# The end of a graph layer as one pipeline over groups of four tiles

### Which function is being tuned?

```python
for n in range(2):                       # layer 0
    A = top_p_attention(Xa, W1, W2, W3)
    Xf = R @ Xf
    Xa = A @ Xa
    Z = Z + Xf @ U1[n].T + Xa @ U2[n].T
h = X + Z
x = layernorm(x + layernorm(h) * ln_g + ln_b)

hp = (x @ W).reshape(n, H, FH)           # layer 1, H = 4, FH = 32
s = einsum('nhf,hf->hn', hp, a[:, :FH])
d = einsum('nhf,hf->hn', hp, a[:, FH:])
# softmax over the neighbours of leaky_relu(s_i + d_j), sum of hp_j, elu
```

### What was edited?

`beside_places` takes the place of `further_neighbours` and the division beside `unresolved_first`: it adds the U products of xf1 and xf2 to z there and stores z into the left half of `zx_dram`, whose right half got x at the kernel's start. `turn_state` gathers both halves in the new order on GpSimd ahead of its loop in `full_rows` and adds `ln_b` to x. `finish_layer0` gathers Xa in the new order and runs over eight groups of four tiles: transpose, U product, sum with the gathered state and row sums, inner norm, outer norm, transpose, W product with the eight score columns appended to W (W times the score vectors, computed once), store. The sum of z and x is in z from the start, as before. `hp` is loaded back inside the first block of `a1`, and its rows are D + 8 wide, not D + 4. `list_rest` comes after, and loads the column numbers only where it has work.

```diff
...
+            sp.wait_ge(z_added, 2 * GROUPS)
+            sp.dma_start(node_view(zx_dram)[:, :, 0:D], z[:, :, :]).then_inc(z_stored, 16)
...
+        def tensor(pe):
+            def turn(g):
+                if g >= 2:
+                    pe.wait_ge(turned_sb, g - 1)
+                if g == GROUPS:
+                    pe.wait_ge(divided, 1)
+                for a in range(4):
+                    t = 4 * (g % GROUPS) + a
+                    src = xf1[:, t, 0:D] if g < GROUPS else xf2[:, t, :]
+                    last = nc.tensor.transpose(turn_ps[g % 2][:, a * P:(a + 1) * P], src, ident[:, :])
+                last.then_inc(turn_done, 1)
+            turn(0)
+            for g in range(2 * GROUPS):
+                if g + 1 < 2 * GROUPS:
+                    turn(g + 1)
+                pe.wait_ge(turned_sb, g + 1)
+                if g >= 2:
+                    pe.wait_ge(z_added, g - 1)
+                for a in range(4):
+                    last = nc.tensor.matmul(out_ps[g % 2][:, a, :], turned[g % 2][:, a * P:(a + 1) * P],
+                                            u1_t[g // GROUPS], start=True, stop=True)
+                last.then_inc(multiplied, 1)
...
         def vector(dve):
             V = nc.vector
+            V.tensor_tensor(xf2[:, :, :], xf2[:, :, :], xf1[:, :, 0:D], ALU.add)
             V.tensor_copy(own_f[:, :], perm[:, 0:1])
             V.drain()
+            V.tensor_tensor(xf2[:, :, :], xf2[:, :, :], rdeg[:, :].unsqueeze(2).to_broadcast([P, T, D]), ALU.mult
+                            ).then_inc(divided, 1)
+            for g in range(2 * GROUPS):
+                if g == GROUPS:
+                    V.drain()
+                part = z[:, 4 * (g % GROUPS):4 * (g % GROUPS) + 4, :]
+                dve.wait_ge(multiplied, g + 1)
+                V.tensor_tensor(part, part, out_ps[g % 2][:, :, :], ALU.add).then_inc(z_added, 1)
             dve.wait_ge(numbered, 16)
...
+def turn_state(nc, zx_dram, perm, zx, ln_b):
+    def parts(new_sem):
+        gathered = new_sem("ts_gathered")
+        def gpsimd(pool):
+            for t in range(T):
+                pool.indirect_dma_start(zx[:, t, :], None, zx_dram,
+                                        bass.IndirectOffsetOnAxis(ap=perm[:, t:t + 1].bitcast(U32), axis=0)
+                                        ).then_inc(gathered, 16)
+            pool.wait_ge(gathered, 16 * T)
+            nc.gpsimd.tensor_tensor(zx[:, :, D:2 * D], zx[:, :, D:2 * D], ln_b.to_broadcast([P, T, D]), ALU.add)
+        return gpsimd
...
+def finish_layer0(nc, xa_dram, perm, ident, u2_t, zx, ln_g, z, l1_w, a_cols, hp_dram):
...
+            for g in range(GROUPS):
+                sp.wait_ge(hp_ready, g + 1)
+                sp.dma_start(node_view(hp_dram)[:, 4 * g:4 * g + 4, :], hp[:, 4 * g:4 * g + 4, :]
+                             ).then_inc(hp_stored, 16)
...
+        @block.gpsimd
+        def _(pool):
+            for t in range(T):
+                pool.indirect_dma_start(xa[:, t, :], None, xa_dram,
+                                        bass.IndirectOffsetOnAxis(ap=perm[:, t:t + 1].bitcast(U32), axis=0)
+                                        ).then_inc(gathered[t // 4], 16)
...
+            def turn_xa(g):
+                pe.wait_ge(gathered[g], 64)
+                if g >= 2:
+                    pe.wait_ge(xa_t_ready, g - 1)
+                for a, t in enumerate(tiles(g)):
+                    last = nc.tensor.transpose(xa_ps[g % 2][:, a * P:(a + 1) * P], xa[:, t, :], ident[:, :])
+                last.then_inc(xa_turned, 1)
+            def apply_u(g):
+                pe.wait_ge(xa_t_ready, g + 1)
+                if g >= 2:
+                    pe.wait_ge(mean1_ready, g - 1)
+                for a in range(4):
+                    last = nc.tensor.matmul(u_ps[g % 2][:, a, :], xa_t[g % 2][:, a * P:(a + 1) * P], u2_t,
+                                            start=True, stop=True)
+                last.then_inc(u_done, 1)
+            def turn_z(g):
+                pe.wait_ge(z_ready, g + 1)
+                if g >= 1:
+                    pe.wait_ge(z_t_ready, g)
+                for a, t in enumerate(tiles(g)):
+                    last = nc.tensor.transpose(z_ps[:, a * P:(a + 1) * P], z[:, t, :], ident[:, :])
+                last.then_inc(z_turned, 1)
+            def apply_w(g):
+                pe.wait_ge(z_t_ready, g + 1)
+                if g >= 1:
+                    pe.wait_ge(hp_ready, g)
+                for a in range(4):
+                    last = nc.tensor.matmul(hp_ps[:, a, 0:HP], z_t[g % 2][:, a * P:(a + 1) * P], w_all[:, :],
+                                            start=True, stop=True)
+                last.then_inc(hp_done, 1)
...
+            for g in range(GROUPS + 2):
+                if g + 1 < GROUPS:
+                    turn_xa(g + 1)
+                    apply_u(g + 1)
+                if g >= 2:
+                    turn_z(g - 2)
+                    apply_w(g - 2)
...
+            def deviation(g, mean_ready, mean, square, var, squared, dev, dev_ready):
+                act.wait_ge(mean_ready, g + 1)
+                for a, t in enumerate(tiles(g)):
+                    last = nc.scalar.activation(square[:, a, :], z[:, t, :], ACT.Square, bias=mean[:, t:t + 1],
+                                                accum_out=var[:, t:t + 1])
+                last.then_inc(squared, 1)
+                act.wait_ge(squared, g + 1)
+                nc.scalar.activation(four(dev, g), four(var, g), ACT.Sqrt, scale=1.0 / D, bias=eps[:, :]
+                                     ).then_inc(dev_ready, 1)
...
+            copy_xa(0)
+            for g in range(GROUPS + 2):
+                if g + 1 < GROUPS:
+                    copy_xa(g + 1)
+                if g < GROUPS:
+                    deviation(g, mean1_ready, mean1, square1, var1, squared1, dev1, dev1_ready)
+                if 0 <= g - 1 < GROUPS:
+                    deviation(g - 1, mean2_ready, mean2, square2, var2, squared2, dev2, dev2_ready)
+                if g >= 2:
+                    copy_z(g - 2)
+                    take_hp(g - 2)
...
+            def add_product(g):
+                dve.wait_ge(u_done, g + 1)
+                for a, t in enumerate(tiles(g)):
+                    V.scalar_tensor_tensor(out=z[:, t, :], in0=u_ps[g % 2][:, a, :], scalar=1.0, in1=zx[:, t, 0:D],
+                                           op0=ALU.mult, op1=ALU.add, accum_out=sum1[:, t:t + 1])
+                V.drain()
+                V.tensor_scalar(four(mean1, g), four(sum1, g), -1.0 / D, None, ALU.mult).then_inc(mean1_ready, 1)
+            def norm_inner(g):
+                dve.wait_ge(dev1_ready, g + 1)
+                V.reciprocal(four(dev1, g), four(dev1, g))
+                for t in tiles(g):
+                    V.scalar_tensor_tensor(out=z[:, t, :], in0=z[:, t, :], scalar=mean1[:, t:t + 1], in1=ln_g,
+                                           op0=ALU.add, op1=ALU.mult)
+                V.drain()
+                for t in tiles(g):
+                    V.scalar_tensor_tensor(out=z[:, t, :], in0=z[:, t, :], scalar=dev1[:, t:t + 1],
+                                           in1=zx[:, t, D:2 * D], op0=ALU.mult, op1=ALU.add,
+                                           accum_out=sum2[:, t:t + 1])
+                V.drain()
+                V.tensor_scalar(four(mean2, g), four(sum2, g), -1.0 / D, None, ALU.mult).then_inc(mean2_ready, 1)
+            def norm_outer(g):
+                dve.wait_ge(dev2_ready, g + 1)
+                V.reciprocal(four(dev2, g), four(dev2, g))
+                V.drain()
+                for t in tiles(g):
+                    V.tensor_scalar(z[:, t, :], z[:, t, :], mean2[:, t:t + 1], dev2[:, t:t + 1],
+                                           ALU.add, ALU.mult)
+                V.drain()
+                V.engine_nop().then_inc(z_ready, 1)
+            for g in range(GROUPS + 2):
+                if g < GROUPS:
+                    add_product(g)
+                if 0 <= g - 1 < GROUPS:
+                    norm_inner(g - 1)
+                if g >= 2:
+                    norm_outer(g - 2)
...
@@ planned_attention @@
+        if own_load is not None:
+            @block.sync
+            def _(sp):
+                sp.dma_start(*own_load).then_inc(own_loaded, 16)
...
+            if own_load is not None:
+                dve.wait_ge(own_loaded, 16)
             own_scores(V, own_score)
...
@@ list_rest @@
-            sp.dma_start(number[:, :], columns.partition_broadcast(P)).then_inc(tile_loaded, 16)
...
@@ full_rows @@
+            if_any(start)(pool)
+            if side_gpsimd is not None:
+                side_gpsimd(pool)
+            if_any(lambda pool: tile_loop(pool, body))(pool)
...
@@ program @@
+                    @block.sync
+                    def _(sp):
+                        sp.dma_start(node_view(zx_dram)[:, :, D:2 * D], rows[:, :, 0:D]).then_inc(x_stored, 16)
+                        sp.wait_ge(x_stored, 16)
...
```

(146 more changed lines are left out.)

120 lines of the change are left out of this document (54 added, 66 removed).

### What does the profiler show before the change?

One profiled execution on the slowest core, in us unless ns is written; L12 is line 12 of the kernel. 1 busy time (PEld: TensorE's weight loads), 2 busy tenths in 40 slices (PEclk: granted clock), 3 DMA queues, 4 the chain that ended last, 5 costly groups with the idle time before them and its releaser, 6 DMA issues. The chain is left out here.

```text
span 3192.2 us, 39726 instructions
## 1 busy us (share of the span) xinstructions
PE 1819.1 (57%) x12781; PEld 1510.0 (47%) x12781; DVE 2207.2 (69%) x5788; ACT 1312.1 (41%) x1934; POOL 1307.7 (41%) x817
## 2 busy tenths in 40 slices
PE   4787678888888689999999971222114010211100
PEld 4787446666666368878878860022114010211100
DVE  4888678878887288888888863788853434746533
ACT  2333268888887166676677640111002000100100
POOL 0000048766876146666665455011110227054273
PEclk9999889999998899999999985566557555555655
DMA  8999400000000132223322220000002111031110
GB/s 314 423 424 424 168 2 5 5 5 5 8 6 5 29 102 93 93 91 93 93 91 92 93 84 12 0 2 2 1 3 80 45 48 50 7 117 53 37 48 27
DMA packets 88727, 261.47 MB, mean 82 GB/s; under 512 B 21408, under 2 KB 48608, under 8 KB 75840
## 3 DMA queue, kind: packets, MB, share of 16 engines
q1 hardware_dynamic: 72640, 232.76, 20.3%
q0 software_dynamic: 15872, 26.12, 3.0%
HBM read 241.36 MB, written 17.47 MB: 81 GB/s over the span
## 5 line engine op out<-in xcount | busy, mean ns | idle before, releaser
L1254 POOL TENSOR_TENSOR l_prob<-l_prob,l_logit 128x1024 f32<-128x1024 f32 x256 | 599.3, 2361 | 591.2 <-ACT l_logit L1274 585.9
L1377 PE MATMUL l_acc_ps<-rows,l_turned 128*128 128x129 f32 x4096 | 572.7, 287 | 50.1 <-ACT l_turned L1283 50.0
L1377 PEld LDWEIGHTS l_acc_ps<-rows,l_turned 128*128 128x128 f32 x4096 | 527.2, 201 | 66.2 <-ACT l_turned L1283 66.2
L1430 DVE MAX8 l_cand<-l_logit 128x8 f32<-128x128 f32 x2048 | 402.3, 276 | 9.4 <-ACT l_logit L1266 4.0
L1283 ACT ACTIVATE l_turned<-l_turn_ps 128x512 f32<-128x512 f32 x512 | 300.7, 602 | 261.1 <-PE l_turn_ps L1366 260.8
L1366 PE MATMUL l_turn_ps<-unit_matrix,l_prob 128*128 128x128 f32 x2048 | 319.8, 286 | 80.5 <-POOL l_prob L1254 77.1
L1366 PEld LDWEIGHTS l_turn_ps<-unit_matrix,l_prob 128*128 128x128 f32 x2048 | 245.4, 147 | 156.8 <-POOL l_prob L1254 111.2
L167 PE MATMUL nb_r_ps<-rows,nb_adj_t 128*128 128x129 f32 x2048 | 254.2, 288 | 103.5 <-DMA nb_adj_t<-adj_tiles 103.5
L1293 ACT ACTIVATE l_prob<-l_logit,l_neg_top 128x1024 f32<-128x1024 f32 x256 | 292.9, 1149 | 19.0 <-DVE l_neg_top L1438 19.0
L167 PEld LDWEIGHTS nb_r_ps<-rows,nb_adj_t 128*128 128x128 f32 x2048 | 249.0, 203 | 108.5 <-issue 55.9
L1353 PE MATMUL l_logit_ps<-k_t,q_t 64*128 64x512 f32 x1024 | 275.0, 636 | 11.1 <-ACT l_logit L1266 8.1
(11 more groups left out here) (325 smaller groups left out, 3042.5 us busy)
## 6 DMA issues: line engine op xcount, KB each, us to landing
adj_rows<-adj SPq DMA_DIRECT2D x32, 2048.0 KB, 19.2
nb_adj_t<-adj_tiles SPq DMA_DIRECT2D x64, 1024.0 KB, 14.8
l_adj_t<-adj_tiles SPq DMA_DIRECT2D x128, 512.0 KB, 3.9
xa_dram<-l_out_tile SPq DMA_DIRECT2D x64, 64.0 KB, 3.7
kv_dram<-kv SPq DMA_DIRECT2D x1, 4096.0 KB, 12.4
hp_dram<-hp SPq DMA_DIRECT2D x1, 2112.0 KB, 9.6
o_number<-columns SPq DMA_DIRECT2D x1, 2048.0 KB, 10.8
pl_number<-columns SPq DMA_DIRECT2D x1, 2048.0 KB, 7.9
```

Source lines behind the costliest of these rows:

```text
L1254: nc.gpsimd.tensor_tensor(p[:, wide(c)], p[:, wide(c)], mask[:, wide(c)], ALU.mult).then_inc(kept_ready, 1)
L1377: last = nc.tensor.matmul(acc_ps[:, :], turned[g % 2][:, a * P:(a + 1) * P], rows[:, 4 * g + a, :], start=(g == 0 and a == 0), stop=(g == ...
L1430: V.max(cand[:, s * G8:(s + 1) * G8], logit[t % 3][:, s * SEG:(s + 1) * SEG])
```

### What were the times without the change?

| what | us |
|---|---|
| median of three runs (3190.47 to 3196.48) | 3194.76 |
| the profiled execution, its time | 3193.93 |
| the profiled execution, its span | 3192.2 |
| scatter of the last `full_rows` tile, start | 2389.45 |
| U products, start and end | 2404.43 to 2440.32 |
| two layer norms, start and end | 2462.52 to 2514.17 |
| W product and scores, start and end | 2572.91 to 2606.20 |
| first gather of layer 1's attention | 2617.60 |
| read-out of an accumulator, ScalarE and VectorE | 0.18 and 0.08 |
| mean granted TensorE clock, share of full | 0.791 |

### What did the forecast say?

The prediction took no engine but whole-array stages in sequence as the bound: 224 us become a 99 us pipeline, 125 us gained, 22 given back, net 103, giving 3092 us, range 3068 to 3116.

### What happened to the run time?

The kernel now needs 3.8% less time.

The kernel takes 3074.38 us (median of four runs, 3072.35 to 3074.68) against 3194.93 us in the same comparison: ratio 0.9624, 95% interval 0.9607 to 0.964, 120.6 us less. The forecast was 3092 us.

A forecast was written before the change was run, and what follows sets the result against it.

The forecast's parts named there:

- That the stages lie one behind another: Xa's reload to layer 1's first gather: no engine bounds it, whole-array stages follow each other, 224 us on the path.
- The pipeline's 99 us: One pipeline from Xa's gathers to layer 1's first gather takes 99 us instead of 224, a gain of 125 us.
- The eight groups and the draining of the last: In the pipeline: 8 x 8.7 us = 70 us, then some 11 us through both norms and the W product.
- ScalarE's pace: In the pipeline ScalarE is slowest, at 8.7 us per group with waits for TensorE's last two products; VectorE about 7.
- 4 + 7 = 11: At the pipeline's end: 4 us for last store and block end, 7 us for the rest listing and entry.
- The reload of hp: At layer 1's start: loading hp back hides behind the first neighbour gathers, adding nothing.
- The store of x: At the kernel's start: it stands alone, about 9 us plus 2 for its block given back.
- The products beside the listing: Two U products, some 22 us, move beside the listing stage, which ends on the scatter's DMA; 3 us allowed.
- GpSimd's add holds VectorE up: Before GpSimd's first tile: gathers of z and x fit idle time, but its 4096-wide add costs 8 us.
- The way to end slower: In the pipeline: groups hardly overlap, some 25 us each, 240 us against 224, giving 3211 us; slower's chance 0.02.

### Why was the prediction right, and which term was off?

**The main cause.** The kernel got 120.6 us faster because the stretch from the last scatter of the recomputation to layer 1's first gather fell from 228.2 to 89.5 us. There the kernel had run stages one after another over all 32 tiles: reload, U products, two norms, store, row gather, W product, scores, store. Three runs that each took one part of the change back priced its parts. With the gathers of state and x behind the recomputation, and no longer in GpSimd's idle time in it, the kernel took 3121.65 us against 3074.38, 47 us more. With the U products of xf1 and xf2 and the store of z as stages of their own, no longer beside the listing's scatter, it took 3110.68 us, 36 us more. With every engine going through all groups in one step before the next, it took 3104.66 us, 30 us more, of which up to 10 us, an estimate, is TensorE's lower clock in the last step. These sum to 114 us. They needn't sum to the gain, since each was taken back alone and the change also has parts that weren't: the scores by eight columns of W (VectorE's products and sums for them took 4.63 + 4.42 + 4.63 + 4.42 = 18.1 us before), the load of x, the reload of Xa and the column numbers are gone, which no run prices, and 18.8 us were given back outside the stretch.

**That the stages lie one behind another and the time goes to their order, right.** The forecast put a 224 us chain of stages on the path and let it be replaced by a pipeline. The engines' busy time there fell by 44 us, the time by 139.

**The pipeline's 99 us, too high: this is the term that was mis-sized.** From the begin of the block that holds the pipeline to layer 1's first gather it took 2496.74 - 2414.12 = 82.6 us. The first rows were there after 7.1 us, as forecast. The eight groups and the draining of the last took 67.4 us and not 81. The step that failed is ScalarE's pace, put at 8.7 us a group. Between ScalarE's copies of Xa it was 4.8 to 5.1 us in the first groups, where the gathers came no faster, once 8.0 us as the first W product joined, with TensorE at its lower clock, and then 6.6 us. That ScalarE sets it held, in a wider form. The forecast doesn't say how its 8.7 us divide. The rows of the kernel before (one-tile operation 0.27 and read-out 0.18 us, eight times; a wide copy 0.58, three times; a root 0.23, twice) come to 5.8 us of work, an estimate, which leaves 2.9 us for the waits for TensorE's last two products. Measured were 5.3 us of work and one wait of 1.28 us (2.27 at the lower clock), so most of the excess was in the waits. The rest lies in the squares: the trace shows one every 0.39 us, read-out included, 1.9 us for a group's four and their root. Taking the W product out a group later on ScalarE alone left the stretch at 89.3 us, since the wait moved to the transposes behind the same product; with TensorE's order changed as well the pace fell to 5.2 us, the stretch to 80.6 us, and the kernel took 3066.43 us. So the pace was ScalarE's 5.3 us of work and TensorE's answer to it. The end was cheaper as well: from the last copy of a product (2488.61) to layer 1's first gather 8.1 us (3.4 to the next block, 4.7 from there), where 4 + 7 = 11 had been put; and 2.6 us were lost ahead of the block, which began 6.9 us after the last scatter's start, where the reload of Xa had begun 4.3 us after it.

**The reload of hp, nothing, right.** It was to hide behind layer 1's first gathers; from the first of them to the end the kernel took 575.6 us and 574.6 before.

**The store of x, 11 us, near.** It stands alone, as forecast: GpSimd's first mask operation moved from 38.89 to 48.06 us, 9.2 later. By the clear of the listing's order list the changed kernel was 7.9 us behind, and the six kernels built from it 8.1 to 15.2, in one profiled execution each, so how much of the 9.2 us is left there isn't settled. No run took the store out.

**The products beside the listing, 3 us, right and even cheaper.** The stage ends on GpSimd's scatter and its DMA. From the clear of its order list to the first rank gather it took 66.3 us, 65.7 before, and 65.5 us with the products taken out again.

**GpSimd's add holds VectorE up, 8 us, right.** The timeline of the changed kernel beside the first tile:

```profile
2024.72 4.33 POOL L527 DMA_INDIRECT state_and_x<-zx_dram,perm  x1 [0.30 <-issue]
...
2041.76 4.49 DVE L2185 SCALAR_TENSOR_TENSOR f_junk<-f_prob,f_mid 128x4096 bf16<-128x4096 f32 x1
...
2044.29 10.62 POOL L531 TENSOR_TENSOR state_and_x<-state_and_x,ln_gb 128x4096 f32<-128x4096 f32 x1 [1.89 <-DMA state_and_x<-zx_dram,perm]
...
2046.33 8.59 DVE L2188 TENSOR_TENSOR f_at_least<-f_above,f_goal 128x1 f32<-128x1 f32 x1
```

One operation on a single column took 8.59 us, where it takes 0.16 us when GpSimd is quiet, and ended with GpSimd's add at 2054.9 us. With the add left out the first tile of the recomputation took 112.4 us, as before the change, against 120.8, and the kernel 3068.04 us. The Trainium skill, page SBUF — State Buffer, section SBUF: two separate sides, says why such a pair collides: VectorE and GpSimd share one pair of ports under an exclusive lock, held for the whole instruction, and a VectorE operation with two SBUF inputs needs it against a GpSimd operation that reads SBUF. The trace agrees both ways: the held operation has two SBUF inputs, and GpSimd's add, begun 2 us before VectorE's wide operation ended, took 10.62 us where it took 8.80 with VectorE idle (in the run with the gathers and the add behind the recomputation).

**The sum.** Forecast 125 us won and 22 given back, net 103; measured 138.7 won in the stretch and 18.8 given back outside it, net 119.9 by the spans. The 17 us of difference are 16.4 from the pipeline and 3.2 from what was given back, less the 2.6 lost ahead of the block. The range, 3068 to 3116 us, held. The way to end slower, groups that hardly overlap, didn't come: even with the steps cut apart the kernel took 3104.66 us.

### What carries over to other kernels?

Where stages of whole arrays follow each other and no engine is busy for more than half of the stretch, price what can move beside an engine that waits anyway before pricing the overlap: here the gathers (47 us) and the products (36 us) that went into other stages' waits were worth more than the interleaving (30 us). The pace of a pipeline isn't the busiest engine's work alone: add each wait for an answer from an engine that works in order, and when you move such a wait, look what stands behind the same instruction on the other engine: with ScalarE's order changed alone nothing was gained, with both orders 6.6 us a group became 5.2. (That TensorE's order alone wouldn't have done is argued and not shown: ScalarE would still wait for the same product.) And whatever is moved to GpSimd beside a busy VectorE should leave wide elementwise operations behind where VectorE's have two SBUF inputs: here the 32 gathers cost next to nothing, one add 8.4 us.

### What did the hardware show that wasn't expected?

- A gather of 128 rows took GpSimd the same 0.94 to 0.95 us and 0.30 us of pause with rows of 1024 bytes (state and x) as with rows of 512 (Xa), so gathering two tensors side by side by one list costs its issue once.
- ScalarE's read-out of an accumulator is a row of 0.18 us, but squares followed each other every 0.39 us with it, while the row of the square itself is 0.39 us long. Adding the two rows counts it twice.
- A gather beside a 4.49 us VectorE operation over the whole tile, with two SBUF inputs, took 4.33 us instead of 0.95 (the first line of the fence above). VectorE's MAX8, MATCH_REPLACE8 and FIND_INDEX8 over 128x4096, 4.4 us each with one wide SBUF input, left GpSimd's scatters beside them at 0.97 us, and so did the 16 adds of the U products, each 0.69 us with one input in PSUM. Which inputs VectorE's operations have decides whether they hold up GpSimd's issue. In the changed kernel this cost nothing, since GpSimd had time.
